# Reordering the opening of a macaron block: statistics ahead of the scale search, two load queues, fewer products before the transposes

### What is the reference?

```python
x = x + 0.5 * ffn(layernorm(x), gate_W, gate_sc, up_W, up_sc, down_W, down_sc)
x = x + attn(layernorm(x), Wqkv, b_qkv, Wout, b_out)      # 16 heads, ALiBi bias, causal
x = x + 0.5 * ffn(layernorm(x), gate_W, gate_sc, up_W, up_sc, down_W, down_sc)

def ffn(y):                       # weights dequantised: table[code] * scale of its block of 32
    g, u = y @ Wg.T, y @ Wu.T     # 2048 columns each
    return (gelu(g) * u) @ Wd.T   # gelu by tanh
```

### What does the change do?

- VectorE: `stats(0)` comes ahead of `scale_bounds()`, and `normalise(0)` ahead of `scale_factors()`; the addition of epsilon for tile 0 is done on VectorE instead of GpSimd. `scale_factors` makes the inverse power of two with an and and an xor in one operation (the product by `onesb` has 2^-25 in it now) in place of an and, a reciprocal and a product; the and moves to `result_factors`, which comes after `y_low`.
- The scale sample of the down weights is loaded by ScalarE's queue, behind x, instead of SyncE's.
- ScalarE: both `y_high` come ahead of `w_high(0)`.
- TensorE: 12 dummy products (4 before) ahead of the product with the scales, and 3 (8 before) between it and the transposes. Gate 0 and up 0 go by parts: products with the high weights, then with the weights' rest, then with the rest of y, each waiting for its own part.

```diff
                 if r == 0:
-                    for w in range(3):
+                    for w in range(2):
                         sp.dma_start(sca[:, w, :], ...)
@@ gpsimd
-            for t, v in ((onesb, 1.0), ...
+            for t, v in ((onesb, BOUND), ...
             def inv_std(k):
-                pool.wait_ge(bn2, SUB * (k + 1))
-                pool.tensor_tensor(ve[:, :], mv[:, :, 1], epst[:, :], ALU.add).then_inc(ve_done, 1)
+                if k > 0:
+                    pool.wait_ge(bn2, SUB * (k + 1))
+                    pool.tensor_tensor(ve[:, :], mv[:, :, 1], epst[:, :], ALU.add).then_inc(ve_done, 1)
@@ scalar
                 act.dma_start(X[:, 2 * h:2 * h + 2, :], xv[:, 2 * h:2 * h + 2, :]).then_inc(x_first[h], 16)
+            act.dma_start(sca[:, 2, :], down_sc[0::HD, :].rearrange("b (c j) -> b c j", j=P)).then_inc(sca_in, 16)
...
-            w_high(0)
             y_high(0, 0, SCORE)
             y_high(0, 1, SCORE + 1)
+            w_high(0)
             w_high(1)
             w_high(2)
-            act.wait_ge(sc_back, 4)
+            act.wait_ge(sc_back, 5)
@@ vector, stats
+                if k == 0:
+                    dve.wait_ge(bn2, SUB)
+                    dve.tensor_scalar(ve[:, :], mv[:, :, 1], EPS, None, ALU.add).then_inc(ve_done, 1)
@@ vector, scale_factors
-                dve.tensor_scalar(scp[:], scm[:].bitcast(I32), 0x7F800000, None, ALU.bitwise_and).then_inc(sc_top, 1)
+                dve.tensor_scalar(w_up[:].bitcast(I32), scm[:].bitcast(I32), 0x7F800000, 0x7F800000, ALU.bitwise_and,
+                                  ALU.bitwise_xor).then_inc(sc_top, 1)
                 dve.wait_ge(sc_top, 2)
-                dve.reciprocal(scm[:], scp[:].bitcast(F32)).then_inc(sc_top, 1)
-                dve.wait_ge(sc_top, 3)
-                dve.tensor_scalar(w_up[:], scm[:], 2.0 ** 14 * W_UP, None, ALU.mult).then_inc(sc_top, 1)
-                dve.wait_ge(sc_top, 4)
@@ vector, the order
+            stats(0)
             scale_bounds()
-            stats(0)
+            normalise(0)
             scale_factors()
             dequant(0)
-            result_factors()
-            normalise(0)
             dequant(1)
             y_low(0, 0, SCORE)
             y_low(0, 1, SCORE + 1)
+            result_factors()
             dequant(2)
             dequant(3)
@@ tensor
+            def opening(r, w, bank):
                 col = slice(0, P)
                 for kt in range(KT):
+                    pe.wait_ge(w_hi, 2 * r + kt + 1)
                     pe.wait_ge(yh_done, kt + 1)
-                    for a in range(2):
-                        pe.matmul(ps[:, GATE, :], WG[:, a, kt, col], yT[:, 0, kt, :], start=(kt == 0 and a == 0), stop=False)
+                    pe.matmul(ps[:, bank, :], w[:, 0, kt, col], yT[:, 0, kt, :], start=(kt == 0), stop=False)
+                for kt in range(KT):
+                    pe.wait_ge(w_lo, 2 * r + kt + 1)
+                    pe.matmul(ps[:, bank, :], w[:, 1, kt, col], yT[:, 0, kt, :], start=False, stop=False)
                 for kt in range(KT):
                     pe.wait_ge(yl_done, kt + 1)
-                    mm = pe.matmul(ps[:, GATE, :], WG[:, 0, kt, col], yT[:, 1, kt, :], start=False, stop=(kt == KT - 1))
+                    mm = pe.matmul(ps[:, bank, :], w[:, 0, kt, col], yT[:, 1, kt, :], start=False, stop=(kt == KT - 1))
@@ tensor, up
+                if N == 0:
+                    opening(1, WU, UP).then_inc(u_ready, 1)
+                    return
@@ tensor, before the transposes
-            for _ in range(WARM // 3):
+            for _ in range(WARM):
                 pe.matmul(ps[:, ACC, :], identb[:, :], mask[:]...)
             pe.wait_ge(scd_done, 1)
             pe.matmul(ps[:, MISC, 0:3 * P], onesb[:, :], scd[:]...).then_inc(sc_ready, 1)
-            for _ in range(2 * WARM // 3):
+            for _ in range(WARM // 4):
                 pe.matmul(ps[:, ACC, :], identb[:, :], mask[:]...)
```

More of the change, by code:

```diff
@@ L37 @@
 W_UP = 2.0 ** 12
+BOUND = 2.0 ** -25
 LOW = 2.0 ** 10
@@ L352, in _ @@
         def _(pool):
-            for t, v in ((onesb, 1.0), (ident, 0.0), (identb, 0.0), (mask, 0.0), (mhalf, -0.5), (epst, EPS), (shift, EXP_SHIFT)):
+            for t, v in ((onesb, BOUND), (ident, 0.0), (identb, 0.0), (mask, 0.0), (mhalf, -0.5), (epst, EPS), (shift, EXP_SHIFT)):
                 pool.memset(t[:], v).then_inc(const_init, 1)
@@ L633, in scale_factors @@
                 dve.wait_ge(sc_top, 1)
-                dve.tensor_scalar(scp[:], scm[:].bitcast(I32), 0x7F800000, None, ALU.bitwise_and).then_inc(sc_top, 1)
+                dve.tensor_scalar(w_up[:].bitcast(I32), scm[:].bitcast(I32), 0x7F800000, 0x7F800000, ALU.bitwise_and,
+                                  ALU.bitwise_xor).then_inc(sc_top, 1)
                 dve.wait_ge(sc_top, 2)
-                dve.reciprocal(scm[:], scp[:].bitcast(F32)).then_inc(sc_top, 1)
-                dve.wait_ge(sc_top, 3)
-                dve.tensor_scalar(w_up[:], scm[:], 2.0 ** 14 * W_UP, None, ALU.mult).then_inc(sc_top, 1)
-                dve.wait_ge(sc_top, 4)
             def result_factors():
+                dve.tensor_scalar(scp[:], scm[:].bitcast(I32), 0x7F800000, None, ALU.bitwise_and).then_inc(sc_back, 1)
+                dve.tensor_scalar(w_down[:, 1:2], w_up[:, 0:1], 2.0 ** -47, None, ALU.mult).then_inc(sc_back, 1)
+                dve.wait_ge(sc_back, 2)
                 p = scp[:].bitcast(F32)
[L644 to L649, removed]
+                dve.tensor_scalar(w_down[:, 0:1], p[:, 0:1], 1.0 / (BOUND * Y_UP * W_UP), None, ALU.mult).then_inc(sc_back, 1)
+                dve.scalar_tensor_tensor(out=w_down[:, 2:3], in0=p[:, 0:1],
+                                         scalar=0.5 * LOW * 2.0 ** 21 / (BOUND * BOUND * Y_UP * W_UP * W_UP), in1=p[:, 1:2],
+                                         op0=ALU.mult, op1=ALU.mult).then_inc(sc_back, 1)
+                dve.wait_ge(sc_back, 4)
+                dve.scalar_tensor_tensor(out=w_down[:, 2:3], in0=w_down[:, 2:3], scalar=1.0 / BOUND, in1=p[:, 2:3], op0=ALU.mult,
+                                         op1=ALU.mult).then_inc(sc_back, 1)
             def stats_att(j):
@@ L893, in gate @@
                 N = NT * f + n
-                if f == 0 and filled(GATES, n):
+                if N > 0 and f == 0 and filled(GATES, n):
                     pe.wait_ge(w_lo, filled(GATES, n))
@@ L906, in gate @@
                     return
+                opening(0, WG, GATE).then_inc(g_ready, 1)
+            def opening(r, w, bank):
                 col = slice(0, P)
                 for kt in range(KT):
+                    pe.wait_ge(w_hi, 2 * r + kt + 1)
                     pe.wait_ge(yh_done, kt + 1)
-                    for a in range(2):
-                        pe.matmul(ps[:, GATE, :], WG[:, a, kt, col], yT[:, 0, kt, :], start=(kt == 0 and a == 0), stop=False)
+                    pe.matmul(ps[:, bank, :], w[:, 0, kt, col], yT[:, 0, kt, :], start=(kt == 0), stop=False)
+                for kt in range(KT):
+                    pe.wait_ge(w_lo, 2 * r + kt + 1)
+                    pe.matmul(ps[:, bank, :], w[:, 1, kt, col], yT[:, 0, kt, :], start=False, stop=False)
                 for kt in range(KT):
                     pe.wait_ge(yl_done, kt + 1)
-                    mm = pe.matmul(ps[:, GATE, :], WG[:, 0, kt, col], yT[:, 1, kt, :], start=False, stop=(kt == KT - 1))
-                mm.then_inc(g_ready, 1)
+                    mm = pe.matmul(ps[:, bank, :], w[:, 0, kt, col], yT[:, 1, kt, :], start=False, stop=(kt == KT - 1))
+                return mm
             def up(f, n):
                 N = NT * f + n
+                if N == 0:
+                    opening(1, WU, UP).then_inc(u_ready, 1)
+                    return
                 if f == 0 and filled(UPS, n):
```

### Where does the old version spend its time?

How to read it: one execution, slowest core, us unless ns; L and a number is a source line. 1 busy time by engine, 2 the same in 40 slices (tenths; PEclk the granted TensorE clock), 3 DMA queues, 4 the chain that set the end, 5 groups by cost and what they waited for, 6 DMA issues and landing times.

```text
span 690.8 us, 13301 instructions
## 1 busy us (share of the span) xinstructions
PE 659.3 (95%) x5037; PEld 435.0 (63%) x5037; DVE 482.0 (70%) x955; ACT 424.5 (61%) x640; POOL 187.4 (27%) x171
## 2 busy tenths in 40 slices
PE   5879989999999999999999999999999999999997
PEld 2445556766667677677677677766666656565664
DVE  6988853568868888877888868887676544454333
ACT  2646533343787877877877887887878743333332
POOL 3444400020343343424424424414334220000000
PEclk9989999999999999999999999999999999999999
DMA  3553000332403302303303206016000000000000
GB/s 99 179 194 105 5 9 1 47 47 37 57 3 48 48 1 48 48 1 54 41 1 68 29 4 86 8 26 78 23 2 3 1 32 1 1 0 31 1 1 31
DMA packets 25320, 25.87 MB, mean 37 GB/s; under 512 B 2602, under 2 KB 23466, under 8 KB 25258
## 3 DMA queue, kind: packets, MB, share of 16 engines
q1 hardware_dynamic: 24714, 24.51, 19.2%
q10 hardware_dynamic: 544, 0.52, 0.3%
HBM read 10.00 MB, written 2.10 MB: 18 GB/s over the span
## 4 chain that ended last, share of the span: by engine, by line
PE 74%; DVE 14%; ACT 5%; issue 4%; DMA 2%; POOL 1%; SPq 0%; DVEq 0%; ACTq 0%
PE ps L888 40%; PE ps L941 6%; PE ps L944 6%; PE ps L943 6%; PE ps L1062 3%; DVE ps L695 3%; DVE il L704 2%; ACT ih L464 2%; PE ps L1039 2%; PE ps L1044 2%; DVE yn L665 2%; PE ps L1003 2%; PE ps L1085 2%; DMA pk<-in_down_pk 2%; PE ps L984 1%
## 5 line engine op out<-in xcount | busy, mean ns | idle before, releaser
L888 PE MATMUL ps<-yT,WU 128*128 128x512 f16 x768 | 187.3, 380 | 6.4 <-DVE il L704 4.2
L888 PE MATMUL ps<-yT,WG 128*128 128x512 f16 x762 | 186.5, 381 | 0.4 <-DVE yT L616 0.4
L402 POOL TENSOR_TENSOR Pl<-Pf,Ph 128x768 f16<-128x768 f32 x64 | 106.1, 1660 | 217.5 <-ACT Ph L510 217.5
L695 DVE SCALAR_TENSOR_TENSOR ps<-ps,w_down,T 128x512 f32<-128x512 f32 x120 | 90.6, 755 | 84.3 <-PE ps L888 79.9
L456 ACT ACTIVATE T<-ps,w_down 128x512 f32<-128x512 f32 x120 | 82.4, 687 | 91.5 <-PE ps L888 90.7
L941 PE MATMUL ps<-WD,ih 128*128 128x256 f16 x480 | 131.5, 274 | 4.7 <-POOL WD L380 3.7
L944 PE MATMUL ps<-WD,il 128*128 128x256 f16 x480 | 131.4, 274 | 0.0
L943 PE MATMUL ps<-WD,ih 128*128 128x256 f16 x480 | 131.4, 274 | 0.0
L888 PEld LDWEIGHTS ps<-yT,WU 128*128 128x128 f16 x768 | 72.8, 98 | 92.2 <-DVE il L704 7.9
L464 ACT ACTIVATE ih<-ps 128x512 f16<-128x512 f32 x120 | 71.3, 594 | 91.9 <-DVE ps L695 91.6
L704 DVE SCALAR_TENSOR_TENSOR il<-ih,ps 128x512 f16<-128x512 f16 x120 | 82.2, 685 | 61.5 <-ACT ih L464 61.3
(11 more groups left out here) (132 smaller groups left out, 866.6 us busy)
## 6 DMA issues: line engine op xcount, KB each, us to landing
QS<-HL SPq DMA_DIRECT2D x48, 128.0 KB, 4.5
KS<-HL SPq DMA_DIRECT2D x48, 128.0 KB, 4.6
out<-X SPq DMA_DIRECT2D x8, 256.0 KB, 2.7
X<-in_x SPq DMA_DIRECT2D x1, 1536.0 KB, 7.2
wqs<-in_wqkv SPq DMA_DIRECT2D x1, 768.0 KB, 4.5
X<-in_x ACTq DMA_DIRECT2D x2, 256.0 KB, 3.2
pk<-in_gate_pk SPq DMA_DIRECT2D x4, 128.0 KB, 2.9
sc<-in_gate_sc SPq DMA_DIRECT2D x4, 128.0 KB, 2.7
```

What stands on the lines that cost most here:

```text
L402: pool.tensor_tensor(Pl[:, p % 2], Pf[:, p % 2], Ph[:, p % 2], ALU.subtract).then_inc(pl_done, 1)
L695: dve.scalar_tensor_tensor(out=up, in0=up, scalar=w_down[:, 1:2], in1=ring((T, Tx), N), op0=ALU.mult, op1=ALU.mult).then_inc(inter_done, 1)
L888: mm = pe.matmul(out, w[:, a, kt, col], b(kt), start=(kt == 0 and j == 0), stop=(kt == KT - 1 and j == 2))
```

### What were the times without the change?

| what | before |
| --- | --- |
| median of 3 runs | 691.37 us |
| the profiled execution: its time | 692.56 us |
| its span | 690.8 us |
| PE busy | 659.3 us, 95% |
| DVE busy | 482.0 us, 70% |
| ACT busy | 424.5 us, 61% |
| POOL busy | 187.4 us, 27% |

### Faster or slower?

About level: a run takes 0.19% less time than it did.

In 20 runs of each, the kernel after takes 690.21 us (median, 689.0 to 691.46) and the kernel before 691.53 us. The ratio is 0.9981, 95% interval 0.9974 to 0.9989: 1.3 us less (0.8 to 1.8 us). The prediction was 690.0 us, range 688.6 to 691.3. The profiled execution after took 690.75 us, 0.5 us above its median, with a span of 688.6 us.

What follows compares the result with a forecast made beforehand. VectorE was taken to bound the first 20 us; statistics and two small scale-search operations leaving its path, less a later search start and one added operation, net 1.3 to 1.5 us, giving 690.0 us, range 688.6 to 691.3.

Steps and rivals of the forecast that it cites:

- VectorE sets the pace of the first 20 us: Opening: VectorE waits for the scale sample until 6.06 us, then has hardly a gap until the first gated product, 20.91 us.
- the statistics of x would leave its path: VectorE, opening: statistics, 1.31 us and about 0.28 us for aggregation, run while the scale sample is still in flight.
- the later waits for loads begin when VectorE frees a buffer: After the opening, as the 6.11 us wait starting at 25.54 us: VectorE's early gain should be carried to the end.
- the size of the saving on VectorE's path: VectorE, opening: net 1.3 to 1.5 us saved by round 2 of the decoding.
- the longer result factors: VectorE, result factors: one more small operation comes in, about 0.15 us.
- Round 2 of the decoding: VectorE, opening: round 2 was to begin at about 15.5 us instead of 16.89 us.
- x's landing: VectorE, opening: with the epsilon addition, makes the scale search start about 0.2 us later than 6.06 us.
- TensorE's parts add nothing: TensorE, opening: gate 0 and up 0 by parts start earlier and have slack against VectorE, so add nothing.
- The strongest way to the other side: TensorE, opening: longer at half clock, first steps take twice as long, TensorE becomes the limit; ends near 692.9 us.
- dummies that were put at nothing: TensorE, opening: the product with the scales, now behind twelve dummies, is hidden behind the normalisation.
- the outcome that was held the likeliest: Whole kernel: faster by over 0.2%, chance 0.49; within 0.2% had 0.39, slower 0.12.

### Why the prediction held, and which steps missed

**The main cause is VectorE's order in the opening: without it there is no gain.** The prediction said that VectorE sets the pace of the first 20 us and that the statistics of x would leave its path, as they would run while the scale sample is still in flight. Before, the statistics stood behind the scale search; after, they run from 3.71 to about 5.8 us, when VectorE had nothing to do, and the normalisation runs while TensorE spreads the scales. From the start of the scale search to VectorE's first gated product (its first operation on what gate 0 and up 0 have given) it took 14.85 us before and 13.37 us after, 1.48 us less. With VectorE's order put back and all else left as after, that stretch was 15.56 us, and the kernel took 692.04 us, ratio 1.0006 (0.9998 to 1.0014), against 690.21 us, ratio 0.9981 (0.9974 to 0.9989), after: the gain was gone.

**The order alone is not enough.** Put into the kernel before with nothing else, it made that stretch 13.99 us, and the kernel took 690.99 us, ratio 0.9993 (0.9984 to 1.0002): about 0.5 us by the ratio, not told from none.

**What VectorE gains reaches the end, for the most part.** The prediction held that the later waits for loads begin when VectorE frees a buffer, so that they move along. With 12 more operations on VectorE's path the first gated product came 4.03 us later, a load that VectorE waits for near 41 us 3.42 us later, and the end 3.5 us later in the trace and 4.07 us later in the median.

**Missed: the size of the saving on VectorE's path.** The terms that the prediction lists add up to 1.31 + 0.28 + 0.37 - 0.2 - 0.15 = 1.61 us, not to 1.3 to 1.5 us. It put the longer result factors at 0.15 us; they took 0.38 us before and 0.75 us after. Round 2 of the decoding began at 16.01 us, 0.88 us earlier and not 1.4 us.

**Missed: the start of the scale search.** The prediction charged 0.2 us for x's landing. In the profiled execution the search started 0.61 us later, and it was the sample that came late, not x. The change's queue is not shown to cost this: with the sample on its old queue the kernel took 690.05 us and the search started at 6.51 us, that time because of x; and from the new queue, issued at the same time, the sample was there at 5.60 us in another execution and at 6.67 us in this one. The term was a landing that varies by about 1 us from execution to execution.

**Missed: that TensorE's parts add nothing.** On VectorE's path up to the first gated product they do add nothing: with the old dummies, the old gate 0 and up 0 and the old order of ScalarE the stretch was 13.38 us against 13.37 us. Yet that kernel took 690.89 us, ratio 0.9992 (0.9984 to 1.0001), and with only the dummy products put back the kernel took 690.69 us, ratio 0.9996 (0.9987 to 1.0005). So the three kernels with VectorE's new order and the old dummies (4 ahead of the product with the scales, 8 behind it) have ratios of 0.9992, 0.9996 and 0.9993, and the two with the new order and the new dummies (12 and 3) have 0.9981 and 0.9978. With the new order, then, the place of the dummies goes with 0.0011 to 0.0018 of the time, 0.8 to 1.2 us (the intervals of single kernels still overlap a little); with the old order the new dummies and the rest of the change gave nothing (1.0006). The gain takes both. The new dummies alone in the kernel before were not run.

How the dummies do it is open. In the trace with the old dummies, gate 0 and up 0 TensorE had no work for 2.24 us, its granted clock fell to 0.5 (1.2 of 2.4 GHz) near 23.7 us, and VectorE waited 1.27 and 0.69 us for its products; in the trace of the order alone it waited 1.26 us. In the kernel after the clock fell near 14.6 us, where VectorE was the slower engine and did not wait for TensorE. The Trainium skill, "TensorE: Matmul & The Clock Gate", Part 1, says that the throttled state is the default and that activity releases it. The trace agrees so far: each of these falls follows a stretch with little or no work. But with only the dummies back the same 2.24 us without work brought no fall before 45 us in the one trace, and VectorE waited for no product between 28 and 35 us. Nor is it how long the clock is low: its mean over an execution is 0.990 to 0.995 in the 20 of the kernel after and 0.995 to 1.000 in the 33 with the new order and the old dummies, which take longer.

A rival for part of the gain is the second stretch at half clock: it lasts about 6.8 us in the trace of the kernel before and in that with VectorE's old order put back, and 3.4 us in that of the kernel after. Single traces do not give its share.

**The strongest way to the other side** was that TensorE would stay at half clock longer and become the limit. It did not in the kernel after: the clock was low from about 14.6 to 18.0 us, before from about 14.8 to 18.2 us.

**How much was luck.** The median lies 0.2 us from the forecast, but not by the forecast's sum alone: VectorE's first gated product came only 0.87 us earlier in the trace, and dummies that were put at nothing go with about 1 us. The ratio, 0.19% below 1, is a hair short of the outcome that was held the likeliest, faster by over 0.2%.

### What carries over to other kernels?

When an engine that sets the pace waits for a load, look for work of its own whose input lands earlier and put it ahead of that wait; count the gain from the landing on, since landings vary by as much as such a change gives. If the loads behind are issued by that engine's progress, most of the gain goes to the end: 3.5 to 4.1 us for 4.03 us here. A faster opening can shift the place where TensorE falls to half clock. In these traces VectorE waited for no product behind a fall near 15 us, and 1.3 us behind one near 24 us. And take the parts of a change back one at a time: here neither the order nor the dummies gave the gain without the other.

### What was not expected?

- **VectorE beside GpSimd.** The two `wf` products of a round took 0.87 us alone and 1.70 us beside GpSimd's subtraction, and in the kernel after two `dU` operations of one input took 1.43 us instead of 0.48 us:

```profile
11.91 1.43 DVE L689 TENSOR_SCALAR dU<-dT 128x256 int32<-128x256 int32 x2
13.27 0.87 DVE L695 SCALAR_TENSOR_TENSOR wf<-dU,w_up,sc 128x256 f32<-128x256 f16 x2
...
18.42 1.70 DVE L695 SCALAR_TENSOR_TENSOR wf<-dU,w_up,sc 128x256 f32<-128x256 f16 x2
```

```profile
11.79 1.41 POOL L382 TENSOR_TENSOR WG<-wf,WG 128x256 f16<-128x256 f32 x2 [4.73 <-ACT WG L445]
...
17.82 2.02 POOL L382 TENSOR_TENSOR WG<-wf,WG 128x256 f16<-128x256 f32 x2 [2.26 <-ACT WG L445]
```

  The Trainium skill, "GPSIMD Engine Reference", section Specifications, says that GpSimd shares its SBUF interfaces with VectorE, with contention for VectorE instructions that have two SBUF inputs or run in a two-port mode. The durations of `wf`, which has more than one SBUF input, agree; whether `dU` runs in such a mode no row shows. Such a slowdown makes an order's worth depend on what GpSimd does meanwhile: with VectorE's order back, the result factors took from 15.03 to 16.66 us, 1.63 us instead of 0.75 us after, beside a subtraction.

- **The granted clock reads 1.00 before TensorE is fast.** In the kernel before, where the column shows 1.00 from 7.3 to 12.0 us, eight dummies of 128x512 took 3.62 us, 0.45 us each; in the kernel after three of them took 0.81 us, 0.27 us each. The two traces hold no record of the clock ahead of 11.4 us before and of 7.7 us after, so the 1.00 in front of these is no measurement; there the pace of the products tells more than that column. First before, then after:

```profile
7.64 3.62 PE L1096 MATMUL ps<-mask,identb 128*128 128x512 bf16 x8
```

```profile
8.13 0.81 PE L1114 MATMUL ps<-mask,identb 128*128 128x512 bf16 x3
```
